# One block of a vision tower: the first norm ended a step ahead, the second norm turned later, h1 in two buffers

## The edit

On VectorE the Newton step and z of duo n+1 move from the middle of step n+1's own masks and maxima to the very end of the step before (`finish_z(n.plus(1))`), and the four packings of duo n+3 stand together just ahead of it. z2 of duo n-2 comes after the sums of attention of duo n-1; h1 therefore has two buffers with a semaphore each. The second row sum comes before the moves of the values. On TensorE `turn_both` is split: z is turned right after the values, z2 after one projection and the turns of x; the second projection stands behind the first turn of p. On ScalarE the first exponential moves between two value copies, the second ahead of the copies of x, and the guess of the root ahead of the last copy of p.

```diff
-        h1 = sb("h1", [P, 2, D], at=one)
+        h1 = sb("h1", [P, 2, 2, D], at=one)
...
-        h1_saved = sem("h1_saved")
+        h1_saved = [sem("h1_saved0"), sem("h1_saved1")]
... ScalarE
                 if n.real():
                     take_vw(n, 1, 0)
+                    exponent(n, 0)
                     take_vw(n, 1, 1)
-                    exponent(n, 0)
                 if key.real():
                     take_z(key)
+                if n.real():
+                    exponent(n, 1)
                 if emb.real():
                     take_x(emb, 1, 0)
                     take_x(emb, 1, 1)
                 if n.real():
-                    exponent(n, 1)
                     take_vw(n, 0, 0)
                     take_vw(n, 0, 1)
...
+                if emb.real() or prev.real():
+                    guess_rstd(n)
                 if n.real():
                     take_p(n, 1)
-                if emb.real() or prev.real():
-                    guess_rstd(n)
... TensorE
-            def turn_both(n):
...
+            def turn_z(n):
+
+                if n.plus(-1).real():
+                    pe.wait_ge(masked, n.count(2, 0))
+                pe.wait_ge(z_ready, n.count(2, 2))
+                for e in range(2):
+                    mm = pe.transpose(z_ps[:, e * P:(e + 1) * P], z[:, e, :], ident[:, :])
+                mm.then_inc(zT_ready, 1)
+
+            def turn_z2(n):
+
+                if n.plus(2).real():
+                    pe.wait_ge(masked, n.count(2, 6))
+                pe.wait_ge(z2_ready, n.count(2, 2))
+                for e in range(2):
+                    mm = pe.transpose(z2_ps[:, e * P:(e + 1) * P], z2[:, e, :], ident[:, :])
+                mm.then_inc(z2T_ready, 1)
...
-                turn_both(n)
+                if key.real():
+                    turn_z(key)
                 if emb.real():
+                    project(emb, 0)
                     turn_x(emb, 1, 0)
                     turn_x(emb, 1, 1)
-                    project(emb, 0)
-                    project(emb, 1)
+                if last.real():
+                    turn_z2(last)
                 if n.real():
                     turn_p(n, 0)
+                if emb.real():
+                    project(emb, 1)
... VectorE
             def step(n):
                 emb, key, prev = n.plus(2), n.plus(1), n.plus(-1)
-                if emb.real():
-                    pack(emb, 1, 0)
-                    pack(emb, 1, 1)
                 if n.real():
                     apply_mask(n, 0)
                     apply_mask(n, 1)
                     maximum(n, 0)
-                finish_z(n)
-                if n.real():
                     maximum(n, 1)
-                if n.plus(-2).real():
-                    finish_z2(n.plus(-2))
                 if prev.real():
                     add_attention(prev, 0)
                     add_attention(prev, 1)
...
+                if n.plus(-2).real():
+                    finish_z2(n.plus(-2))
                 if n.real():
                     sum_and_invert(n, 0)
...
                 if n.real():
+                    sum_and_invert(n, 1)
                     move_vw(n, 0)
                     move_vw(n, 1)
-                    sum_and_invert(n, 1)
-                if n.plus(3).real():
-                    pack(n.plus(3), 0, 0)
...
-                if n.plus(3).real():
-                    pack(n.plus(3), 0, 1)
...
+                if n.plus(3).real():
+                    for e in range(2):
+                        for h in range(HALVES):
+                            pack(n.plus(3), e, h)
+                finish_z(n.plus(1))
```

More of the change, by code:

```diff
@@ L376, in save_h1 @@
                     sp.dma_start(h1_dram[:, bass.ds(place, 2), :],
-                                 h1[a * IMAGES:(a + 1) * IMAGES, :, :]).then_inc(h1_saved, 16)
+                                 h1[a * IMAGES:(a + 1) * IMAGES, m.k % 2, :, :]).then_inc(h1_saved[m.k % 2], 16)
             def next_strip(m):
@@ L397, in _ @@
             steps(sp, step)
-            sp.wait_ge(h1_saved, 32 * DUOS)
+            for k in range(2):
+                sp.wait_ge(h1_saved[k], 32 * ((DUOS + 1 - k) // 2))
             def load_h1(j):
@@ L501, in _ @@
             pool.wait_ge(z2T_done, 2 * DUOS)
-            pool.wait_ge(h1_saved, 32 * DUOS)
+            for k in range(2):
+                pool.wait_ge(h1_saved[k], 32 * ((DUOS + 1 - k) // 2))
             def mlp(halves):
@@ L643, in _ @@
             act.wait_ge(p_ready, TILES)
-            act.wait_ge(h1_saved, 32 * DUOS)
+            for k in range(2):
+                act.wait_ge(h1_saved[k], 32 * ((DUOS + 1 - k) // 2))
             act.wait_ge(z2T_done, 2 * DUOS)
@@ L764, in project @@
                 mm.then_inc(proj_ready, 1)
-            def turn_both(n):
-                key, last = n.plus(1), n.plus(-2)
-                if n.real():
[L770 to L780, removed]
+            def turn_z(n):
[12 more added lines that the diff above has]
+                mm.then_inc(z2T_ready, 1)
             def keys(m, i):
@@ L1040, in finish_z2 @@
                 for e in range(2):
-                    norm_apply(1, e, h1[:, e, :], z2[:, e, :], z2_ready)
+                    norm_apply(1, e, h1[:, last.k % 2, e, :], z2[:, e, :], z2_ready)
             def apply_mask(n, e):
@@ L1073, in add_attention @@
                     dve.wait_ge(pv_ready, m.count(2, 2))
[L1074 to L1077, removed]
+                    until(dve, h1_saved[m.k % 2], m.k // 2 * 32)
+                    until(dve, z2_ready, m.count(2, -2))
+                dve.tensor_tensor(h1[:, m.k % 2, e, :], y_ps[:, e * D:(e + 1) * D], h0[:, m.tile(e) % HALF_W, :],
                                   ALU.add).then_inc(h1_done, 1)
@@ L1105, in step @@
                         dve.wait_ge(h1_done, prev.count(2, e + 1))
-                        dve.bn_stats(stats[:, 1, e, :], h1[:, e, :]).then_inc(stats_done[1], 1)
+                        dve.bn_stats(stats[:, 1, e, :], h1[:, prev.k % 2, e, :]).then_inc(stats_done[1], 1)
+                if n.plus(-2).real():
+                    finish_z2(n.plus(-2))
                 if n.real():
@@ L1128, in step @@
                     dve.wait_ge(stats_done[1], prev.count(2, 2))
-                if n.plus(3).real():
-                    pack(n.plus(3), 0, 1)
+                    until(dve, z2_ready, prev.count(2, 0))
                 for which, m in ((1, prev), (0, emb)):
@@ L1162, in _ @@
             dve.wait_ge(p_ready, TILES)
-            dve.wait_ge(h1_saved, 32 * DUOS)
+            for k in range(2):
+                dve.wait_ge(h1_saved[k], 32 * ((DUOS + 1 - k) // 2))
             sum_row(SUMS - 1).then_inc(row_summed, 1)
```

## What the kernel has to compute

```python
h = patches(x) @ w.T + b                          # 64 images, 196 places, 768 -> 128
z = layernorm(h)                                   # first norm
s = einsum('qbhd,kbhd->qkbh', q(z), k(z)) / 8      # 8 heads of 64, causal along the IMAGES (64)
h = h + softmax(mask(s), axis=keys) @ v(z) @ Wo.T  # h1
z2 = layernorm(h)                                  # second norm
ew = top2_router(z2.mean(axis=places))             # weights of 6 experts per image
out = h + sum_e ew[e] * (gelu(z2 @ W1[e] + b1[e]) @ W2[e] + b2[e])
```

## The kernel as it stood

| | |
|---|---|
| time, median of 3 runs | 1118.09 us (1117.69 to 1118.62) |
| profiled execution | 1116.81 us, span 1115.1 us |
| TensorE busy | 1021.8 us (92%) |
| VectorE busy | 862.9 us (77%) |
| ScalarE busy | 785.3 us (70%) |
| GpSimd busy | 232.9 us (21%) |
| TensorE busy between 50 and 800 us of the span | 690.52 of 750 us |
| chain that ended last | PE 70%, DVE 23%, issue 4% |

### Profiler output for the unedited kernel

One profiled execution on the slowest core, in us unless ns is written; L12 is line 12 of the kernel. 1 busy time (PEld: TensorE's weight loads), 2 busy tenths in 40 slices (PEclk: granted clock), 3 DMA queues, 4 the chain that ended last, 5 costly groups with the idle time before them and its releaser, 6 DMA issues.

```text
span 1115.1 us, 29030 instructions
## 1 busy us (share of the span) xinstructions
PE 1021.8 (92%) x10475; PEld 937.3 (84%) x10475; DVE 862.9 (77%) x2325; ACT 785.3 (70%) x1624; POOL 232.9 (21%) x255
## 2 busy tenths in 40 slices
PE   3899999999999999999999999998499999999998
PEld 2888888888888888888888888887399999999997
DVE  1577777877778877778777888887768888888887
ACT  2577667676777667776676767667378888888885
POOL 2122222322223222223222232222300000000000
PEclk9999999999999999999999999999689999999999
DMA  9760625153333515260606060000001111111111
GB/s 183 146 110 11 106 44 77 31 91 65 52 60 61 89 30 83 36 110 11 105 12 110 11 110 11 7 11 11 25 15 44 44 44 43 43 43 43 43 44 46
DMA packets 114643, 63.10 MB, mean 57 GB/s; under 512 B 90939, under 2 KB 114264, under 8 KB 114520
## 3 DMA queue, kind: packets, MB, share of 16 engines
q1 hardware_dynamic: 114232, 60.98, 30.1%
q10 hardware_dynamic: 288, 0.46, 0.1%
HBM read 48.58 MB, written 12.85 MB: 55 GB/s over the span
## 4 chain that ended last, share of the span: by engine, by line
PE 70%; DVE 23%; issue 4%; SPq 1%; DMA 1%; ACT 0%; POOL 0%; DVEq 0%
PE bank L762 12%; PE bank L711 9%; PE bank L709 9%; PE bank L710 9%; DVE z L1013 8%; PE bank L749 6%; PE s_ps L819 5%; DVE smax L1054 5%; DVE newt L1005 5%; PE bank L827 4%; PE bank L940 4%; DVE sm L1048 3%; PE s_ps L711 2%; PE s_ps L709 2%; PE s_ps L710 2%
## 5 line engine op out<-in xcount | busy, mean ns | idle before, releaser
L565 ACT ACTIVATE vw<-bank 64x512 f32<-64x512 f32 x294 | 173.4, 590 | 136.8 <-PE bank L808 132.0
L660 ACT ACTIVATE g<-bank,b_col 128x392 f32<-128x392 f32 x256 | 150.6, 588 | 54.0 <-PE bank L711 44.8
L474 POOL TENSOR_TENSOR sm<-sm,smax 128x512 f32<-128x512 f32 x98 | 103.8, 1059 | 397.8 <-DVE smax L1054 397.8
L1048 DVE TENSOR_TENSOR sm<-s_ps,mask 128x512 f32<-128x512 f32 x98 | 63.2, 686 | 128.5 <-PE s_ps L819 128.5
L1242 DVE TENSOR_TENSOR g_lo<-g,g_hi 128x392 fp32r<-128x392 f32 x192 | 108.6, 566 | 54.6 <-ACT g_hi L668 51.9
L762 PE MATMUL bank<-twT,xT 128*128 128x128 f32 x1176 | 140.7, 277 | 0.0
L481 POOL TENSOR_TENSOR pe_<-pe_,sinv 128x512 f32<-128x512 f32 x98 | 102.4, 1045 | 176.9 <-DVE sinv L1068 176.9
L762 PEld LDWEIGHTS bank<-twT,xT 128*128 128x128 f32 x1176 | 136.6, 194 | 0.0
L575 ACT ACTIVATE qk<-bank 128x512 f32<-128x512 f32 x196 | 117.1, 598 | 27.2 <-PE bank L711 3.9
L709 PE MATMUL bank<-zT_hi,qk_hi 128*128 128x256 f32 x392 | 115.3, 294 | 0.0
L711 PE MATMUL bank<-zT_lo,qk_hi 128*128 128x256 f32 x392 | 111.2, 284 | 0.0
(11 more groups left out here) (148 smaller groups left out, 2367.3 us busy)
## 6 DMA issues: line engine op xcount, KB each, us to landing
xbuf<-in_x SPq DMA_DIRECT2D x84, 448.0 KB, 10.4
h_dram<-h SPq DMA_DIRECT2D x98, 64.0 KB, 2.1
h_in<-h_dram SPq DMA_DIRECT2D x64, 98.0 KB
out<-o_sb SPq DMA_DIRECT2D x64, 98.0 KB
w_raw<-in_L_ffn_W SPq DMA_DIRECT2D x2, 511.5 KB
w_raw<-in_L_ffn_W SPq DMA_DIRECT2D x2, 448.0 KB
tw_raw<-in_L_tok_w ACTq DMA_DIRECT2D x1, 384.0 KB, 3.4
wq_raw<-in_L_attn_Wq SPq DMA_DIRECT2D x1, 256.0 KB, 4.1
```

Of the source, the lines that this page charges most:

```text
L474: pool.tensor_tensor(sm[:, e, :, :], sm[:, e, :, :], smax[:, e, :].unsqueeze(2).to_broadcast([P, HEADS, IMAGES]), ALU.subtract).then_inc(s ...
L565: act.activation(vw[q * IMAGES:(q + 1) * IMAGES, e, a, :, :], vw_ps[e][q][a * IMAGES:(a + 1) * IMAGES, :].rearrange("p (t f) -> p t f", f= ...
L660: act.activation(g[:, ring(j, s, halves, 4), :], bank[ring(j, s, halves, 3)][:, 0:PT], ACT.Gelu, bias=b1_col[:, t:t + 1]).then_inc(gelu_do ...
```

## Expected

TensorE was taken to bound the first stage: 15.36 - 1.06 = 14.30 us per step, plus 0.08 us for small waits, 14.38 us. Saving 0.98 us in each of 46 steps, 45 us in all, gave 1073 us, range 1066 to 1090.

## Measured

Run time went down by 4.9%.

The changed kernel takes 1064.28 us (median of 4 runs, 1063.37 to 1064.74) against 1118.36 us before: a ratio of 0.9514, 95% interval 0.9497 to 0.953, 54.1 us less. The forecast was 1073 us, 1066 to 1090: the right direction and the right main mechanism, 8.7 us too little.

The account below looks back on a forecast made before the run.

Parts of the forecast that it names:

- TensorE sets the pace and waits once per step for VectorE's list: First stage: TensorE bounds the 15.36 us step; its turn of z waits about 1.06 us for VectorE, once per step.
- A step can fall to 15.36 - 1.06 = 14.30 us: First stage on TensorE: its own work stays, only the 1.06 us wait goes, so a step can take 14.30 us.
- 0.08 us per step for small waits of the new order: First stage: allowance for small waits, as the new order fits with little slack; it makes the step 14.38 us.
- ScalarE's ring needs about 14.0 us and just fits: ScalarE, next in line in each first-stage step: its ring needs about 14.0 us, 0.3 less than TensorE's.
- z2 turned some 2 us later, as a part of the gain: TensorE, first stage: z2 is turned some 2 us later, behind a projection and two turns of x.
- The other side, later masks because VectorE waits for the guess: VectorE waits for ScalarE's guess, later masks delay ScalarE: 0.45 us more per step, near 1139 us; chance of slower 0.04.

## Afterwards

### Why the prediction was right in direction and short by 9 us

The main cause, shown: TensorE stood still once per step, behind the value products, because VectorE had to do masks, a maximum, the Newton step and z, another maximum and then z2, one after the other, before the turn of z2 could start. Moving the Newton step and z into VectorE's idle time at the end of the step before, and nothing else but the packings with them, takes the kernel from 1118.5 to 1080.5 us, and in the steps without a row sum it brings the step from 15.36 to 14.20 us, against 14.14 with the whole change.

The other 16 us lie mostly in two places. In the last steps VectorE also sums a row of z2 (1.08 us), which with this one move stands between z and the masks and holds up the masks and so z2: in nine steps TensorE waited 0.84 to 0.90 us for it, and about 9 us lie in the last ten steps. In the whole change, where z2 is turned later and the guess of the root comes earlier, such a step takes 14.41 us, against 15.19; which of the two absorbs the row sum was not run by itself. With the row sums put ahead of the Newton step instead, and both turns still together, the kernel takes 1066.7 us. Another 5 us are one step of 19.15 us in which TensorE stands 3.24 us for something that the profile does not name; this cause stays open.

- *TensorE sets the pace and waits once per step for VectorE's list: right, but the wait was for z2.* After the change the chain that ended last is 89% TensorE, and the wait for z and z2 is gone but for four at the end of the stage (6.0 us). The prediction called the waiting operation the turn of z. It was the turn of z2, which stood ahead of it: with only TensorE's two turns taken apart and z2's put later, z was turned without a wait.
- *A step can fall to 15.36 - 1.06 = 14.30 us: the step that failed, mis-sized.* It took the profile's idle time, 1.06 us, as the cost of the wait. That idle time runs from the modelled end of the last value product, which is shown 0.39 us long. In the unbroken stream the next matmul starts 0.24 us after that product's start (417.94 to 418.18), in the kernel before 1.45 us (414.75 to 416.20). The wait cost 1.45 - 0.24 = 1.21 us, 0.15 more than the idle column says; 15.36 - 1.21 = 14.15 us, and 14.14 us is what a step took. Times 46 steps this is 7 us. The Trainium skill, "TensorE: Matmul & The Clock Gate", section "Step-by-step: what each phase is for", says that the drain of one matmul overlaps the fill of the next in a stream. The 0.24 us between two starts, beside the 0.39 us shown for one matmul, agree with it.
- *0.08 us per step for small waits of the new order: wrong for the plain steps.* None came there; this is 46 x 0.08 = 3.7 us. Together with the 7 us above, about 10.6 us: 1073 less that is 1062.4, near the 1064.3 us measured, and the range ended at 1066. Eight late steps did lose 0.26 us each, 2.1 us together.
- *ScalarE's ring needs about 14.0 us and just fits: not contradicted, but the new order of TensorE needs ScalarE's new order.* The step of 14.14 us shows that the ring takes no longer than that; its 14.0 us were an estimate that no run measures. With the old order of ScalarE and of the sums in the otherwise changed kernel TensorE waited 0.78 us per step for the first division, and the kernel took 1109.2 us. The same reordering alone in the kernel before took 1120.7 us, no gain, and with the first norm moved alone the old order was good for steps of 14.20 us. So the reordering is a condition of TensorE's new order, not a gain.
- *z2 turned some 2 us later, as a part of the gain: at most in the steps with row sums.* Turned later alone, the kernel took 1112.4 us: z2's turn no longer waited, and the projection waited instead, for the sums of attention that stand behind z2 in the same list of VectorE. All of the change but the first norm's move took 1101.7 us; there the first turn of p waited, at the end of the same list.
- *The other side, later masks because VectorE waits for the guess: did not come about in the plain steps.* VectorE waited 1.53 us for the guess, and the masks still began 1.23 us after the scores' start, as before. Where a row sum stands behind z the masks did come later, 2.18 us after the scores; there the first turn of p came late by about 0.2 us. It weighed more with the first norm alone moved, where the guess also comes 0.5 us later: the masks of such a step came 2.67 us after the scores, and TensorE waited 0.85 us for z2.

One rival is left untested. In its old place the moved piece took 2.07 us, and 0.88 us of this is one small operation that took 1.04 us beside GpSimd's subtraction and 0.16 us in its new place. How much of the 1.21 us per step would have gone if only this delay had been taken away, no run shows.

### What to carry to other kernels

When TensorE waits for an engine's in-order list, take out of the list what could have run in that engine's idle time earlier; turning the last link later, alone, mostly handed the wait to the next link here (1112.4 us, of 1118.5). Price a TensorE wait by the distance between the starts of the matmuls around it, less the distance in an unbroken stream (1.21 us here), not by the idle column (1.06 us). Look also at the steps that do something extra (here 12 of 49): they decide whether the slack of a common step is enough.

### What the runs showed of the hardware

One small operation of the Newton step (128 x 4, from two tensors in SBUF) has a median of 1.04 us before and 0.16 us after. In the timeline of the kernel before it is the last of these lines:

```profile
412.16 0.15 DVE L1002 SCALAR_TENSOR_TENSOR newt<-moments,guess 128x4 f32<-128x4 f32 x1
...
412.33 1.04 POOL L474 TENSOR_TENSOR sm<-sm,smax 128x512 f32<-128x512 f32 x1 [5.97 <-DVE smax L1054]
412.35 1.04 DVE L1005 SCALAR_TENSOR_TENSOR newt<-newt,guess 128x4 f32<-128x4 f32 x1
```

Before the change it began at 412.35 us, just behind GpSimd's subtraction (412.33 us, 1.04 us long), and ended with that; after the change it runs while GpSimd does nothing. So the piece taken out of VectorE's list was 2.07 us long (412.16 to 414.23), while in its new place it takes 1.20 us (412.35 to 413.55). The Trainium skill, "SBUF — State Buffer", section "Who interferes with whom", says that a VectorE instruction with two SBUF inputs contends with a GpSimd instruction that reads SBUF. This pair agrees. z2 kept a delay: its two operations take 1.16 us together beside GpSimd's subtraction after the change, against 0.60 us for the two of z without it. Its cause was not tested by itself.
